# First-pass score products of an attention kernel placed on row halves of TensorE in pairs, with whole operand stacks in DRAM and new instruction orders

**Profile.** One profiled execution on the slowest core, in us unless ns is written; L12 is line 12 of the kernel. 1 busy time (PEld: TensorE's weight loads), 2 busy tenths in 40 slices (PEclk: granted clock), 3 DMA queues, 4 the chain that ended last, 5 costly groups with the idle time before them and its releaser, 6 DMA issues.

```text
span 1359.9 us, 27238 instructions
## 1 busy us (share of the span) xinstructions
PE 1279.9 (94%) x7170; PEld 923.3 (68%) x7170; DVE 951.7 (70%) x6175; ACT 855.3 (63%) x2061; POOL 642.7 (47%) x777
## 2 busy tenths in 40 slices
PE   6878899999999999999999999999879999999997
PEld 5445566567566656756666675764735899999996
DVE  3887997996998799699879969982563345322221
ACT  2434497787868878796886978787666422222221
POOL 2557454456355345634635562471210555555552
PEclk9998899999999999999999999999898999999999
DMA  5210751554185176328517533743772464346552
GB/s 194 85 56 16 171 94 34 133 126 94 64 164 95 40 148 133 81 75 153 101 34 181 101 78 91 150 90 92 155 162 93 144 217 152 117 139 234 183 180 77
DMA packets 103138, 160.66 MB, mean 118 GB/s; under 512 B 34178, under 2 KB 57352, under 8 KB 98632
## 3 DMA queue, kind: packets, MB, share of 16 engines
q1 hardware_dynamic: 86760, 106.52, 35.4%
q0 software_dynamic: 16224, 52.40, 11.4%
HBM read 161.82 MB, written 46.53 MB: 153 GB/s over the span
## 4 chain that ended last, share of the span: by engine, by line
PE 68%; DVE 11%; ACT 3%; issue 3%; POOL 2%; DMA 2%; SPq 0%; DVEq 0%; ACTq 0%; POOLq 0%
PE fr L687 21%; PE xs L687 14%; PE xs L982 10%; PE ob L1000 10%; PE ob L888 7%; DVE over L1411 2%; PE xs L690 2%; ACT pt L1157 2%; PE fr L690 2%; DMA xyf<-xy_d 2%; DVE nhi L1322 1%; DVE nh L1325 1%; DVE lo L1324 1%; DVE lo L1321 1%; ACT over L1167 1%
## 5 line engine op out<-in xcount | busy, mean ns | idle before, releaser
L1157 ACT ACTIVATE pt<-fr 128x512 f32<-128x512 f32 x512 | 277.5, 619 | 30.6 <-PE fr L687 27.7
L1411 DVE CUSTOM_DVE_ANT_0 over<-fr,over 128x256 f32<-128x256 f32 x512 | 198.9, 418 | 80.7 <-ACT over L1167 73.5
L1167 ACT ACTIVATE over<-fr 128x256 f32<-128x256 f32 x512 | 180.0, 391 | 62.0 <-PE fr L687 54.1
L687 PE MATMUL fr<-qs,ks 128*128 128x512 f32 x512 | 189.8, 455 | 4.0 <-DVE nmax L1411 1.4
L687 PE MATMUL fr<-ks,qs 128*128 128x256 f32 x512 | 173.3, 355 | 13.4 <-DVE nmax L1411 6.0
L1721 POOL TENSOR_TENSOR m<-m,e 128x1024 f32<-128x1024 f32 x32 | 75.8, 2370 | 185.0 <-DVE m L1347 185.0
L1226 ACT ACTIVATE mid<-xs,w1s 128x128 f32<-128x128 f32 x156 | 44.5, 368 | 164.0 <-PE xs L982 164.0
L982 PEld LDWEIGHTS xs<-znT,w1s 128*128 128x128 f32 x1248 | 145.3, 192 | 2.6 <-ACT znT L1214 0.8
L982 PE MATMUL xs<-znT,w1s 128*128 128x128 f32 x1248 | 146.6, 275 | 0.0
L687 PEld LDWEIGHTS fr<-qs,ks 128*128 128x128 f32 x512 | 88.0, 190 | 83.6 <-issue 49.7
L1000 PE MATMUL ob<-w2s,mid 128*128 128x256 f32 x624 | 142.4, 380 | 0.6 <-DVE ot L1657 0.6
(11 more groups left out here) (217 smaller groups left out, 2793.7 us busy)
## 6 DMA issues: line engine op xcount, KB each, us to landing
parts_d<-parts SPq DMA_DIRECT2D x32, 512.0 KB, 4.2
ks<-parts_d SPq DMA_DIRECT2D x128, 128.0 KB, 4.1
qs<-parts_d SPq DMA_DIRECT2D x128, 128.0 KB, 4.6
xy_d<-xy SPq DMA_DIRECT2D x32, 256.0 KB, 3.9
kd<-diff_d SPq DMA_DIRECT2D x128, 64.0 KB, 4.6
xyf<-xy_d SPq DMA_DIRECT2D x32, 256.0 KB, 4.5
rows_d<-row SPq DMA_DIRECT2D x32, 256.0 KB, 3.9
diff_d<-diff SPq DMA_DIRECT2D x16, 256.0 KB, 2.5
```

The lines of the kernel that those rows point to most:

```text
L687: return pe.matmul(o, l, r, start=first, stop=last)
L1157: act.activation(pt[:, t % 2, h, :], fr_bank(b, "st", 16 * g + n)[:, :], ACT.Exp, scale=D ** -0.5)\
L1167: act.activation(over[:, (16 * g + n + 64 * b) % NREL, :], fr_bank(b, "fs", 16 * g + n)[:, S // 2:S], ACT.Relu)\
L1411: v.tensor_tensor_reduce(rest, fr_bank(b, "fs", 16 * g + n)[:, 0:S // 2], rest, 1.0, -BIG, ALU.add, ALU.max, nmax[:, g % 2, 4 * h + t:4 * ...
```

**Timings so far.**

- time, median of 3 runs: 1359.22 us (1358.85 to 1367.31)
- profiled execution, its own time: 1361.64 us
- span of the profile: 1359.9 us, granted TensorE clock 0.98
- PE busy: 1279.9 us (94%)
- PE weight load busy: 923.3 us (68%)
- DVE busy: 951.7 us (70%)
- ACT busy: 855.3 us (63%)
- POOL busy: 642.7 us (47%)
- chain that ended last: PE 68%, DVE 11%, ACT 3%

**Task.**

```python
# x: (8, 512, 256); NH = 16 heads, D = 16
x = x + _L0_xattn_ref(_layernorm(x), ctx_1024, ctx_1024, mask, Wq, Wk, Wv, Wo, inv_temp)
x = _layernorm(x) ...                      # what the next block reads
q = (hn @ wq + bq).reshape(b, s, NH, D).transpose(0, 2, 1, 3)
k = (hn @ wk + bk).reshape(b, s, NH, D).transpose(0, 2, 1, 3)
v = (hn @ wv + bv).reshape(b, s, NH, D).transpose(0, 2, 1, 3)
scores = jnp.einsum('bhqd,bhkd->bhqk', q, k) / jnp.sqrt(jnp.float32(D))
attn = jax.nn.softmax(scores, axis=-1)
o = jnp.einsum('bhqk,bhkd->bhqd', attn, v)
...
idx = jnp.argmax(logits, axis=-1)          # one of 8 experts for each token
mid = relu(hn2 @ w1[e] + b1[e]);  y = mid @ w2[e] + b2[e]
```

**Change tried.** Two heads form a pair. The even one's four bands lie on partitions 0 to 63, the odd one's on 64 to 127, and the first pass takes the operands of a block as slices of 64 partitions, where it took all 128. The blocks of two heads are issued one right behind the other, in two PSUM banks: both products of the first, then both of the second. The row of the maximum is row 64 for the even heads and row 0 for the odd ones, in the other half of the stack, so the first pass does not read it and it is no longer zeroed. The second pass still takes 128 partitions. In DRAM the parts are stored as whole stacks of 64 rows of a head (four DMAs for one of each part, all bands written), and a stack is loaded by two DMAs of 64 partitions for each operand where there were four of 16. The planned times, and so the order of instructions on each engine, are replaced by new tables, separate for the first, the second, the middle and the last batch element; the feed-forward part has its own lists.

```diff
+STEADY = {
...
+    "fs": (235.1318, 238.8267, 240.1454, 241.5813, 245.2277, 246.9466, 250.2014, 251.2533, 252.7224, 253.2598,
+        256.1438, 256.1538, 257.0125, 257.7048, 258.879, 262.3959, 277.8666, 279.5622, 284.3004, 287.4539,
+        288.3846, 289.7628, 293.5264, 294.4074, 300.8852, 305.4361, 305.4461, 306.3299, 310.7306, 322.1102,
...
+AT = (FIRST, SECOND) + (STEADY,) * (B - 3) + (LAST,)
+WHEN = {
...
 def due(b, kind, n=0):
-    first, shift, stretch = PLACE[kind in X_PART][0], *PLACE[kind in X_PART][1][b]
-    return b * PERIOD + first + shift + stretch * (AT[kind][n] - first)
+    if kind == "fs":
+        return b * PERIOD + AT[b][kind][n // 2] + n % 2 * 1e-5
+    return b * PERIOD + AT[b][kind][n]
+
+
+COUNTS = {kind: len(at) * (2 if kind == "fs" else 1) for kind, at in STEADY.items()}
 
 
 def turns(*kinds):
-    order = sorted((due(b, kind, n), b, kind, n) for b in range(B) for kind in kinds for n in range(len(AT[kind])))
+    order = sorted((due(b, kind, n), b, kind, n) for b in range(B) for kind in kinds for n in range(COUNTS[kind]))
...
-STACK, KEYS = 16 * 9, 16 * 4
+STACK, KEYS, MAXIMA = 16 * 4, 16 * 2, 16 * 2
+MAX_ROW = (4 * D, 0)
+SPOT = (0, 2, 1, 3)
+STACKED, KEYED = (0, 0, 1, 1), (0, 1, 0, 1)
...
-        parts_d = dram("parts_d", (4, NH * D, S))
-        diff_d = dram("diff_d", (2, NH * D, S // 2))
+        q_d = dram("q_d", (NH, 4 * D, S))
+        k_d = dram("k_d", (NH, 4 * D, S))
+        kd_d = dram("kd_d", (NH, 4 * D, S // 2))
...
-                    if name == "d":
-                        dst, src = diff_d[:, mt * P:(mt + 1) * P, :], diff[:, :, :]
-                    else:
-                        dst, src = parts_d[2 * which:2 * which + 2, mt * P:(mt + 1) * P, :], parts[:, which, :, :]
-                    sp.dma_start(dst.rearrange("j p s -> p j s"), src.bitcast(F32)).then_inc(parts_stored[which], 16)
+                    dst = (q_d, k_d, kd_d)[which]
+                    src = diff if name == "d" else parts[:, which, :, :]
+                    for r, part in enumerate(STACKED if name == "q" else KEYED):
+                        sp.dma_start(dst[mt * HP:(mt + 1) * HP, D * r:D * r + D, :], src[:, part, :].bitcast(F32))\
+                          .then_inc(parts_stored[which], 16)
 
             def stack_load(b, g):
                 yield due(b, "sl", g)
@@ -617,40 +1014,36 @@
                 if last is not None:
                     fr_written(sp, last[0], "fs", 16 * last[1] + 15)
                 for which in (0, 2):
-                    sp.wait_ge(parts_stored[which], 32 * b + 16 + 16 * (g // 2))
-
-                def rows(part):
-                    return parts_d[part, 64 * g:64 * g + 64, :].rearrange("(h d) s -> d h s", d=D)
-
-                def diff_rows(part):
-                    return diff_d[part, 64 * g:64 * g + 64, :].rearrange("(h d) s -> d h s", d=D)
-
-                for r, part in enumerate((0, 0, 1, 1)):
-                    sp.dma_start(qs[D * r:D * r + D, sl, :].bitcast(F32), rows(part)).then_inc(stack_loaded[slot], 16)
-                for r, part in enumerate((0, 1, 0, 1)):
-                    sp.dma_start(kd[D * r:D * r + D, 4 * (g % 2):4 * (g % 2) + 4, :].bitcast(F32), diff_rows(part))\
-                      .then_inc(stack_loaded[slot], 16)
-                sp.dma_start(qs[4 * D:4 * D + 1, sl, :].bitcast(F32).rearrange("o h (t c) -> o (h t) c", c=P),
-                             zrow[:, :]).then_inc(stack_loaded[slot], 16)
+                    sp.wait_ge(parts_stored[which], 64 * (2 * b + g // 2 + 1))
+
+                for odd in range(2):
+                    r = slice(4 * D * odd, 4 * D * odd + 4 * D)
+                    sp.dma_start(qs[r, sl.start + 2 * odd:sl.start + 2 * odd + 2, :].bitcast(F32),
+                                 q_d[4 * g + odd:4 * g + 4:2, :, :].rearrange("h r s -> r h s")).then_inc(stack_loaded[slot], 16)
+                for odd in range(2):
+                    r = slice(4 * D * odd, 4 * D * odd + 4 * D)
+                    sp.dma_start(kd[r, 4 * (g % 2) + 2 * odd:4 * (g % 2) + 2 * odd + 2, :].bitcast(F32),
+                                 kd_d[4 * g + odd:4 * g + 4:2, :, :].rearrange("h r s -> r h s")).then_inc(stack_loaded[slot], 16)
 
             def keys_load(b, g):
                 yield due(b, "sk", g)
                 last = before(b, g, 2, G)
                 if last is not None:
                     fr_written(sp, last[0], "st", 16 * last[1] + 15)
-                sp.wait_ge(parts_stored[1], 32 * b + 16 + 16 * (g // 2))
-                for r, part in enumerate((2, 3, 2, 3)):
-                    sp.dma_start(ks[D * r:D * r + D, 4 * (g % 2):4 * (g % 2) + 4, :].bitcast(F32),
-                                 parts_d[part, 64 * g:64 * g + 64, :].rearrange("(h d) s -> d h s", d=D))\
-                      .then_inc(keys_loaded[g % 2], 16)
+                sp.wait_ge(parts_stored[1], 64 * (2 * b + g // 2 + 1))
+                for odd in range(2):
+                    r = slice(4 * D * odd, 4 * D * odd + 4 * D)
+                    sp.dma_start(ks[r, 4 * (g % 2) + 2 * odd:4 * (g % 2) + 2 * odd + 2, :].bitcast(F32),
+                                 k_d[4 * g + odd:4 * g + 4:2, :, :].rearrange("h r s -> r h s")).then_inc(keys_loaded[g % 2], 16)
 
             def max_load(b):
                 for g in range(G):
                     yield due(b, "cl", g)
-                    sl = slice(4 * SLOT[g], 4 * SLOT[g] + 4)
                     fr_read(sp, b, "ct", g)
-                    sp.dma_start(qs[4 * D:4 * D + 1, sl, :].bitcast(F32).rearrange("o h (t c) -> o (h t) c", c=P),
-                                 cT[:, :].bitcast(F32)).then_inc(c_loaded, 16)
+                    for odd, r in enumerate(MAX_ROW):
+                        first = 4 * SLOT[g] + 2 * odd
+                        sp.dma_start(qs[r:r + 1, first:first + 2, :].bitcast(F32).rearrange("o h (t c) -> o (h t) c", c=P),
+                                     cT[2 * NT * odd:2 * NT * (odd + 1), :].bitcast(F32)).then_inc(c_loaded, 16)
 
...
             def first_pass(b, g):
-                for n in range(16):
-                    t, h = n // 4, n % 4
+                for n in range(0, 16, 2):
+                    t = n // 4
                     yield due(b, "fs", 16 * g + n)
                     slot = SLOT[g]
                     if n == 0:
                         pe.wait_ge(stack_loaded[slot], STACK * (b * SLOT.count(slot) + SLOT[:g + 1].count(slot)))
                         pe.wait_ge(keys_loaded[g % 2], KEYS * (2 * b + g // 2 + 1))
-                    o = fr_slot(b, "fs", 16 * g + n)
-                    left, key = qs[:, 4 * slot + h, t * P:(t + 1) * P], 4 * (g % 2) + h
-                    mm(o[:, 0:S // 2], left, ks[:, key, 0:S // 2])
-                    mm(o[:, S // 2:S], left, kd[:, key, :]).then_inc(fr_full, 1)
+                    pair_ = [(fr_slot(b, "fs", 16 * g + n + odd), slice(4 * D * odd, 4 * D * odd + 4 * D), SPOT[n % 4 + odd])
+                             for odd in range(2)]
+                    for o, r, h in pair_:
+                        mm(o[:, 0:S // 2], qs[r, 4 * slot + h, t * P:(t + 1) * P], ks[r, 4 * (g % 2) + h, 0:S // 2])
+                        mm(o[:, S // 2:S], qs[r, 4 * slot + h, t * P:(t + 1) * P], kd[r, 4 * (g % 2) + h, :])\
+                            .then_inc(fr_full, 1)
 
...
-                    sl = 4 * SLOT[g] + h
+                    sl = 4 * SLOT[g] + SPOT[h]
                     if n == 0:
-                        pe.wait_ge(c_loaded, 16 * (G * b + g + 1))
+                        pe.wait_ge(c_loaded, MAXIMA * (G * b + g + 1))
                     o = fr_slot(b, "st", 16 * g + n)
-                    mm(o[:, :], ks[:, 4 * (g % 2) + h, t * P:(t + 1) * P], qs[:, sl, :]).then_inc(fr_full, 1)
+                    mm(o[:, :], ks[:, 4 * (g % 2) + SPOT[h], t * P:(t + 1) * P], qs[:, sl, :]).then_inc(fr_full, 1)
 
...
+                    col_ = 2 * NT * (h % 2) + NT * (h // 2) + t
                     v.tensor_tensor_reduce(rest, fr_bank(b, "fs", 16 * g + n)[:, 0:S // 2], rest, 1.0, -BIG, ALU.add, ALU.max,
-                                           nmax[:, g % 2, 4 * h + t:4 * h + t + 1])\
+                                           nmax[:, g % 2, col_:col_ + 1])\
                      .then_inc(fr_signal(b, "fs", 16 * g + n), 1)
 
...
-                gp.memset(ks[4 * D:4 * D + 1, :, :].bitcast(F32), 1.0).then_inc(p_set, 1)
+                for pair_, (odd, r) in itertools.product(range(2), enumerate(MAX_ROW)):
+                    ins = gp.memset(ks[r:r + 1, 4 * pair_ + 2 * odd:4 * pair_ + 2 * odd + 2, :].bitcast(F32), 1.0)
+                ins.then_inc(p_set, 1)
...
-                        yield slot_due(n, 1.85 * half)
+                        yield next(at)
```

More of the change, by code:

```diff
@@ L65 @@
[L65 to L83, removed]
[23 rows of a table removed]
-    "VWo": (7.332, 8.061, 21.936, 32.146),
[26 rows of a table removed]
-    "st_x": (-15.912, 3.065),
[38 rows of a table removed]
+FIRST = {
```

(251 more changed lines are left out.)

43 lines of the change are left out of this document (14 added, 29 removed), and 442 rows, old and new, of tables (AT, FIRST, LAST, SECOND).

**Forecast.** The prediction took TensorE to bound the kernel where the change acts, until VectorE is full. From 1359 us it took 60, two thirds of the saving, for about 1299; predicted 1300 us, range 1255 to 1350.

**After the run.** The edit cost 8.2% of the run time.

The changed kernel takes 1474.97 us (median of four runs, 1473.17 to 1477.4) against 1363.16 us for the kernel before on the same chip: a ratio of 1.0822, 95% interval 1.0773 to 1.0871. It is 8% slower, where 1300 us and a gain were forecast.

A forecast was written before the change was run, and what follows sets the result against it.

The forecast's parts named there:

- The bytes stored double: Stores of whole stacks: twice the bytes, but with the DMA engines at 0.47, nothing was counted.
- The first pass was priced at 313.7 us of TensorE: First pass: 173.3 + 140.4 us of TensorE, 1.23 us for two blocks; running them side by side saves 80 to 105 us.
- the middle two products that were counted on: First pass: in the order A1 A2 B1 B2 only A2 and B1 overlap, a quarter off (78 us).
- TensorE time that goes away there was to shorten the kernel: Steady stretches: TensorE hardly waits, so its saved time shortens the kernel until VectorE, 87 to 89% busy, is full.
- two thirds of it kept: First-pass saving: VectorE's cap and bank waits leave two thirds, some 60 us.
- a pair wants two of four banks at once: First pass: a pair's need for two of four banks brings TensorE some waits, within the two thirds counted.
- The feed-forward part was to stay as it was: Feed-forward part: 160 us in its stretch, with TensorE at 150.6, stays.
- The new orders, counted as nothing: New instruction orders: may take idle time off the start; nothing was counted.
- The way to the other side: First pass: halves run one after the other, height changes cost 0.1 us for 256 pairs, about 1385 us; slower 0.10.

**Why the prediction was wrong.**

The main cause of the loss is the way in which the whole stacks are stored, and beside it that the shorter first pass left TensorE too little to do, so that its clock fell. The change cost 112 us. Giving the stores a destination with 128 as its slowest dimension in place of 8 heads, with the same bytes and the same DMAs, took 56 of them off (1474.97 to 1418.5 us); these are the fast stores below. Taking the pairs out as well took off another 25 (1393.1 us). Of the rest, 16 to 21 us are the new instruction lists of the feed-forward part, which ran 307 to 313 us with them and 291.5 with the old ones.

- The bytes stored double, and because the DMA engines' mean share was 0.47 nothing was counted for it. This step failed worst. The mean share of the DMA engines was no bound; what mattered was who issues the stores and over how many engines each goes. SyncE's issue time for them rose from 25 to 180 us, eight of them stood one after the other on the chain of waits of a batch element, and they moved 177 to 186 GB/s at a share of 0.51 to 0.53, where the fast stores moved 365 at 1.03. The Trainium skill, "DMA: Bandwidth & Descriptors", "Why a DMA increments its semaphore by 16 and not by 1", states that a DMA's engines are the largest number up to 16 that divides the slowest dimensions of both sides, so 8 for 8 heads; the share of about a half agrees. The store's least hold on the queue fell with it, from 565 ns with 8 heads to 319 with 128 rows.
- The first pass was priced at 313.7 us of TensorE, 1.23 for two blocks, and running them side by side was to take 80 to 105 us off. The mechanism held and the term was mis-sized. The products of the two heads start 0.01 us apart, all four in two steps, so that more of them overlaps than the middle two products that were counted on. But the price was too high: the two groups' busy times had been added although their products overlap (their union is 207.1 us), and one after the other, two blocks take 0.55 to 0.60 us to the next product at full clock, where the pair takes 0.43. And each change between full and half height costs, so that a lone pair gained nothing over two full-height blocks (0.07 to 0.10 us longer, from the product ahead to the one behind), and two pairs in a row gained 0.16 to 0.18 us. With what TensorE did at the low clock counted at half its time, its busy time before the feed-forward part is about 944 us in both kernels with pairs, slow stores or fast, and 966 in the kernel before and in both without pairs: some 22 us saved by this estimate, not 80 to 105.
- TensorE time that goes away there was to shorten the kernel, until VectorE is full, with two thirds of it kept. This failed in the first pass itself. There TensorE waits in turn for the maxima of ScalarE and VectorE, and less work means only more waiting. With fast stores, in one such stretch of 3.4 us, it was busy for 2.05 us with pairs and 2.24 without; with pairs the granted clock then fell to 1.2 GHz for 13.7 us, without them it stayed at 2.4. Over the kernel with fast stores, pairs mean 191 us at the low clock and their absence 79. Before the feed-forward part TensorE was busy for 157 of them with pairs and for 59 without; half of that is lost, 49 us more for the 22 saved, and 7 us more of idle time come on top. Together that is the 33 us by which the two profiles differ there; the three terms come from the same busy times, so their sum is no proof of its own. The Trainium skill, "TensorE: Matmul & The Clock Gate", "A second HAM failure mode: psum-queue depth-cycling", tells of TensorE idling for short moments between groups of products as it cycles through PSUM banks, often enough that its clock goes down and up; this case's trace agrees, with waits of 0.3 to 0.7 us ahead of the fall. Waits of 0.2 to 0.7 us stand at the same place without pairs, where the clock held.
- That a pair wants two of four banks at once and so brings TensorE some waits was right in kind. With fast stores, products into these banks wait 28.7 us for VectorE's maxima with pairs and 21.6 without; in the kernel before it was 16.5.
- The feed-forward part was to stay as it was. It did not: 310.0 us against 291.5, with 14.4 us of waits ahead of products of the first layer that were not there before and for which the trace names no cause. The old lists on the same work gave 291.5 again, so it is the lists. Which step of them holds it up was not tried.
- The new orders, counted as nothing, were worth 39 to 59 us, for with the old ones the same work took 1513.7 us in place of 1474.97, and 1477.5 with fast stores in place of 1418.5.
- The way to the other side was that the halves run one after the other and that each change of height empties the array, at 0.1 us for each pair, a price that stood on no row. The halves ran side by side. But a cost at the changes of height is there: at full clock a lone pair starts 0.42 us after the product ahead of it, where two full-height blocks start 0.21 after it, and the product behind starts 0.21 us after the pair's last one in place of 0.12. It takes most of the gain away; the 112 us are lost elsewhere.

With more work put into the first pass, each pair's products issued twice beside fast stores, the low clock fell from 191 to 92 us, and of about 65 us of added work 17.5 showed in the profiles and 31 in the medians. The products were of half height as before, so the clock answers to how much TensorE does in these stretches. That run was slower than without the doubling, so it does not make up for the pairs by itself. What stays open is the small rest of 6 to 14 us between the kernel without pairs, with fast stores, and the kernel before, ahead of the feed-forward part. Its 192 stores still take 100 us of issue time against 25 for 48; what that costs was not tried.

**What to carry to other kernels.**

Before a store is counted as free because the DMA engines have room, look at the slowest dimension of its destination and at the queue that issues it; one more DMA in an in-order queue delays all that stand behind it. Work taken from TensorE in a stretch where it waits for another engine in small bites buys nothing there, and can cost the clock for the stretch after. To size such a saving, take the distance from start to start, from the product ahead of the change to the one behind it, not mean times or the sum of two groups' busy times.

**What was not expected of the hardware.**

A store of 256 KB whose destination begins with 8 heads held SyncE's queue for 1254 ns in the median (the key part), and for 607 ns when it began with 128 rows. Two blocks on row halves, alone among full-height products, took TensorE 2.71 us from a product ahead to one behind, where two full-height blocks took 2.55. A kernel without the pairs, with more TensorE work, was faster than with them at either kind of store: 1460.5 against 1474.97 us, and 1393.1 against 1418.5.
